# Self-attention: the high part of the attended values ahead of the keys' rounding, the low part between two quantisations

### What does this kernel compute?

```python
B, N, D, H, DH = 64, 256, 256, 16, 16      # as the inputs are drawn
def _fq(x, delta, zp, n_bits):
    xi = round(x / delta) + zp
    return (clip(xi, 0.0, 2.0 ** n_bits - 1.0) - zp) * delta
h1 = _ln(x, ln1_g, ln1_b)
q, k, v = h1 @ wq, h1 @ wk, h1 @ wv        # then split into H heads
sim = einsum(_fq(q, dq, 128., 8), _fq(k, dk, 128., 8)) * SCALE
attn = softmax(sim)
out = einsum(_fq(attn, dw, 0., 8), _fq(v, dv, 128., 8))
x = out @ wo + bo + x
```

### Which lines change?

In ScalarE's list `high_o` of element t-2 goes from behind the exponential of unit 4 to ahead of `round_k`, which stands between the exponentials of units 3 and 4. In VectorE's list `low_o` of t-2 goes from behind the quantisation of unit 2 of element t-1 to ahead of it. No operation is added, removed or altered.

```diff
@@ ScalarE: emit
                         round_q(t + 1, j + 1)
                     if cur:
                         exp(t, j, 3)
-                    if prep:
-                        round_k(t + 1, j + 1)
-                    if cur:
-                        exp(t, j, 4)
                     if done:
                         high_o(t - 2, j - 2)
+                    if prep:
+                        round_k(t + 1, j + 1)
+                    if cur:
+                        exp(t, j, 4)
                     if prep:
                         widen_q(t + 1, j + 1)
                     if cur:
@@ VectorE: emit
                     if quant:
                         quantise(t - 1, j - 1, 0)
                         quantise(t - 1, j - 1, 1)
-                        quantise(t - 1, j - 1, 2)
                     if done:
                         low_o(t - 2, j - 2)
                     if quant:
+                        quantise(t - 1, j - 1, 2)
                         quantise(t - 1, j - 1, 3)
```

More of the change, by code:

```diff
@@ L582, in emit @@
                         exp(t, j, 3)
+                    if done:
+                        high_o(t - 2, j - 2)
                     if prep:
@@ L586, in emit @@
                         exp(t, j, 4)
-                    if done:
-                        high_o(t - 2, j - 2)
                     if prep:
```

### Where does the old version spend its time?

How to read it: one execution, slowest core, us unless ns; L and a number is a source line. 1 busy time by engine, 2 the same in 40 slices (tenths; PEclk the granted TensorE clock), 3 DMA queues, 4 the chain that set the end, 5 groups by cost and what they waited for, 6 DMA issues and landing times. The chain is left out here.

```text
span 3088.5 us, 86891 instructions
## 1 busy us (share of the span) xinstructions
PE 2923.1 (95%) x32844; PEld 2059.4 (67%) x32844; DVE 2491.2 (81%) x5061; ACT 2040.1 (66%) x3749; POOL 1618.2 (52%) x1966
## 2 busy tenths in 40 slices
PE   7999999999999689999999799999999999999995
PEld 4666666666666478878888556666666666666663
DVE  5999999999999678888888667777777777777764
ACT  6888888888888366777776445555555555555553
POOL 6777777777777456676666423333333333333222
PEclk9999999999999799999999899999999999999996
DMA  2111111011110131212121200000000000000000
GB/s 87 36 36 37 36 36 36 31 35 36 36 36 30 37 91 57 65 57 65 61 62 57 76 18 26 33 32 33 32 33 33 33 33 27 31 32 24 19 17 28
DMA packets 92230, 125.09 MB, mean 41 GB/s; under 512 B 32173, under 2 KB 42152, under 8 KB 91432
## 3 DMA queue, kind: packets, MB, share of 16 engines
q1 hardware_dynamic: 91816, 119.54, 11.9%
HBM read 69.12 MB, written 50.33 MB: 39 GB/s over the span
## 5 line engine op out<-in xcount | busy, mean ns | idle before, releaser
L527 ACT ACTIVATE a_e<-a_scores_ps,pre_mul_score 128x1024 f32<-128x1024 f32 x512 | 575.4, 1124 | 141.9 <-PE a_scores_ps L330 141.7
L715 DVE TENSOR_TENSOR a_p<-a_e,a_spread_ps 128x1024 uint8<-128x1024 f32 x512 | 597.9, 1211 | 84.4 <-PE a_spread_ps L357 84.4
L793 POOL TENSOR_TENSOR a_folded<-a_e 128x512 f32<-128x512 f32 x384 | 480.5, 1274 | 78.1 <-DVE a_z L703 53.6
L1969 ACT ACTIVATE ff_gate<-ff_g_ps,last_bias_g 128x512 f32<-128x512 f32 x256 | 175.7, 686 | 316.3 <-PE ff_g_ps L141 312.1
L2027 DVE SCALAR_TENSOR_TENSOR ff_u<-ff_a_ps,last_bias_a,ff_gate 128x512 f32<-128x512 f32 x256 | 190.5, 744 | 200.8 <-PE ff_a_ps L141 119.0
L1261 ACT ACTIVATE a_e<-a_scores_ps,pre_mul_score 128x512 f32<-128x512 f32 x320 | 214.8, 691 | 150.8 <-PE a_scores_ps L1133 145.7
L141 PE MATMUL ff_out_ps<-last_w_hi,ff_u_lo 128*128 128x256 f16 x1024 | 280.3, 274 | 0.0
L141 PE MATMUL ff_out_ps<-last_w_lo,ff_u_hi 128*128 128x256 f16 x1024 | 280.3, 274 | 0.0
L141 PE MATMUL ff_out_ps<-last_w_hi,ff_u_hi 128*128 128x256 f16 x1024 | 280.3, 274 | 0.0
L2309 POOL TENSOR_TENSOR ff_rstd<-ff_var_eps,last_half_power 128x4 f32<-128x4 f32 x32 | 32.3, 1008 | 450.5 <-DVE ff_part_total L2156 351.6
L1396 DVE TENSOR_TENSOR a_p<-a_e,a_spread_ps 128x512 uint8<-128x512 f32 x320 | 214.0, 687 | 30.7 <-PE a_spread_ps L1182 30.4
(11 more groups left out here) (323 smaller groups left out, 8600.3 us busy)
## 6 DMA issues: line engine op xcount, KB each, us to landing
a_xs<-x_dram SPq DMA_DIRECT2D x64, 256.0 KB, 2.8
x<-a_y SPq DMA_DIRECT2D x64, 256.0 KB, 2.6
a_x_ring<-x SPq DMA_DIRECT2D x64, 256.0 KB, 2.7
x<-a_x_ring SPq DMA_DIRECT2D x64, 256.0 KB, 2.8
last_x<-x SPq DMA_DIRECT2D x32, 512.0 KB, 3.6
out_dram<-ff_z_wide SPq DMA_DIRECT2D x32, 512.0 KB, 2.8
a_ctx<-ctx_turned_dram SPq DMA_DIRECT2D x64, 77.0 KB, 2.6
ff_ctx<-ctx_dram SPq DMA_DIRECT2D x32, 154.0 KB
```

The lines of the kernel that those rows point to most:

```text
L527: nc.scalar.activation(e[:, j % 2, u], scores_ps, ACT.Exp, scale=score_mul[:, 0:1]).then_inc(s["exp_out"], 1)
L715: nc.vector.tensor_tensor(p_bytes[u], e[:, j % 2, u], spread_ps[u % 2][:].unsqueeze(2).to_broadcast([P, HU, TT, N]), ALU.mult).then_inc(s[ ...
L793: nc.gpsimd.tensor_tensor(folded[:, u], e[:, j % 2, u, :, 0], e[:, j % 2, u, :, 1], ALU.add).then_inc(s["fold_out"], 1)
L1969: nc.scalar.activation(gate[:, f % 2], g_ps[f % 2][:], ACT.Gelu, bias=bias_g[:, f:f + 1], scale=1.0 / (SZ * SW)).then_inc(s["gate_out"], 1)
```

### How fast was the old version?

| | |
|---|---|
| median of 3 runs | 3089.22 us (3088.31 to 3089.75) |
| profiled execution | 3090.32 us, span 3088.5 us |
| busy over the span | TensorE 95%, VectorE 81%, ScalarE 66%, GpSimd 52% |
| 400 to 700 us (self-attention), busy | TensorE 292.0, VectorE 272.3, ScalarE 260.3, GpSimd 229.7 us |
| granted TensorE clock, 400 to 700 us | 1.00 of full speed |

### Faster or slower?

The kernel needs nearly the same time, 0.45% more.

The changed kernel takes 3105.19 us (median of 5 runs, 3103.14 to 3107.68), against 3089.22 us before (median of 5 runs, 3088.30 to 3095.73). The medians lie 16 us apart. The ratio over all the runs is 1.0045, with an interval of 1.0034 to 1.0057, which is 11 to 18 us. The profiled execution has a span of 3105.9 us.

What follows compares the result with a forecast made beforehand. It took a closed ring through VectorE, GpSimd's split and the spread matmul to bound each block, unshortened by the change. Net +0.06 us per block on TensorE and ScalarE, times 64, added about 4 us: 3093 us, within 3086 to 3108.

Steps and rivals of the forecast that it cites:

- The sum behind 3093 us: Over 64 blocks, net +0.06 us each on TensorE and ScalarE, about 4 us in all; VectorE's later quantisation mostly absorbed.
- the one case priced for that term, 3113 us: VectorE's later fourth quantisation not absorbed: 0.38 us in each of 64 blocks, 24 us, giving 3113 us.
- The delay of the exponential: On ScalarE, o_hi ahead of the fifth exponential: its 0.63 us less 0.14 overlap makes that exponential about 0.48 us later.
- The scores of unit 5: On TensorE, they would start near 514.52 instead of 514.07, after the later fifth exponential.
- TensorE's new idle time: Ahead of the scores of unit 5, TensorE would stand idle for 0.45 us.
- The exponential of unit 5 hardly moves: On ScalarE, this exponential would hardly start later, since o_hi no longer stands ahead of it.
- The net on the ring of TensorE and ScalarE: Transpose and spread of unit 3 go 0.45 us later, values matmuls gain 0.39 back: +0.06 us per block.
- the 0.39 us gained back: On TensorE, the gap between the spread of unit 3 and the values matmuls goes, with low_o one quantisation earlier.
- I expect this mostly absorbed: On VectorE, the fourth quantisation starts up to 0.4 us later, mostly absorbed because the first quantisation can also drift later.

### Why was the prediction right in its direction and four times too small?

It forecast 3093 us, that is +4 us, within 3086 to 3108; measured were 3105.19 us, +16 us. The time lies inside the range, 3 us below its upper end, but not where most weight was put: a time within 0.2% was given 0.50, and one slower by over 0.2%, which came, 0.38. The range held by its width. The sum behind 3093 us lacked the term that made most of the loss, and the one case priced for that term, 3113 us, lay above the range.

The main cause of the measured outcome: with the high part of the attended values ahead of the keys' rounding, ScalarE starts the fifth exponential, that of unit 4, 0.48 us later (a unit is two heads; each has its scores, exponential, spread and quantisation). On TensorE the delay passes through the scores of unit 5 to the spread of unit 3. From there it passes over VectorE, through the fourth quantisation and the low part of z (the normalised input, transposed for a later element), back to TensorE's output projection, which must wait for the PSUM bank that the low part of z reads. Each block grows from 15.79 to 16.02 us, and 64 x 0.233 = 14.9 us. Moving the projection behind one more spread, with nothing else of the changed kernel altered, brought the time back to 3089.34 us, and the same exchange on the kernel before changed nothing (3090.79 us, against 3090.70). Moving the transpose of z behind the spread of unit 3 instead brought the changed kernel to 3088.74 us.

- The delay of the exponential, put at 0.48 us from durations and overlaps, was right: from the fourth exponential's start to the fifth's it took 1.89 us before and 2.37 after. The scores of unit 5 were forecast 0.45 later and came 0.49 later against the fourth exponential (3.09 to 3.58). TensorE's new idle time ahead of them, also put at 0.45, shows as 0.30 us on the matmuls and 0.58 on their weight load, where 0.25 stood before.
- "The exponential of unit 5 hardly moves" did not hold: it starts 507.29 - 503.19 = 4.10 us behind the fourth exponential, against 514.87 - 510.98 = 3.89 before. No loss is traced to it.
- The net on the ring of TensorE and ScalarE, forecast as +0.06 us, was right in size: from the fourth exponential to the values matmuls (the matmuls with the flattened values) it grew by 0.08 us in one block and by 0.05 in the median of all, and in the two kernels with the projection or the transpose moved, in which the way over VectorE was opened, a block took 15.82 us, 0.03 more than before.
- The reason given for the 0.39 us gained back was wrong in the main. The forecast said that the early low part removes the wait of the values matmuls. With the ScalarE half alone and the low part in its old place, they started 0.29 us behind the spread of unit 3, against 0.64 before and 0.22 with the whole change, and the time was 3107.77 us. The wait was room between an early spread and the low part; a later spread fills it. So about 0.07 us came from the early low part, the block was no shorter for it (16.02 against 16.03 us), and the right net came by luck: most of what was booked as a gain was a delay that did not reach the values matmuls in any case.
- The step that failed is "I expect this mostly absorbed". The forecast saw that the fourth quantisation would start up to 0.4 us later (it did, by 0.35 against the values matmuls), and looked for slack only where VectorE's list begins again, at the first quantisation of the next block. It didn't follow what stands directly behind the fourth quantisation. There the low part of z had none: the projection began 0.22 us after its end before and 0.21 after. The term was taken as about 0 and measured 0.21 us a block. The absorption that it hoped for did exist on VectorE: once the projection stood behind one more spread, the first quantisation drifted 0.22 us later against the values matmuls and a block took 15.82 us. In the changed kernel the way over the low part of z came first.
- The worst case, 0.38 us in each block and 3113 us, named this same fourth quantisation, but all of its delay. It came to about half of that: the projection came 0.35 us later, but the scores of unit 7 behind it only 0.21, since before they had waited for an exponential and not for the projection.

About 1 us of the 16 lies outside the blocks' growth. That is less than the runs of one kernel differ by (3103.14 to 3107.68), and it was not looked into.

### What carries over to other kernels?

When an operation is moved ahead on an engine with a list in fixed order, follow the one that it delays from engine to engine until a wait shows slack in the trace, and check each hop for it: the distance from the end of one to the start of the next. A distance that stays the same small one in every block and in kernels where all around it moved (here 0.21 to 0.22 us) points to no slack, even when no wait is listed there. A wait that vanishes is no gain where the work ahead of it has only become later. And when two engines' lists are reordered together, each half is to be costed alone: here the ScalarE half alone gave all of the loss (3107.77 us), and adding the VectorE half to it changed nothing that could be measured.

### What was unexpected?

The binding wait was not listed under its cause. In the kernel before, the output projection at 501.68 shows no idle time at all ahead of it, and in the changed kernel its 0.36 us on the weight load and 0.21 us on the matmul are put down to "issue", though in five of the six kernels the projection began 0.21 or 0.22 us after the low part of z ended. In the sixth, the kernel before with the projection behind one more spread, it was 0.43 (502.56 - 502.13), and this is what slack looks like. It waits for several engines at once (both parts of the attended values, the low part of z, the keys' rounding, the residual). The Trainium skill, Perfetto Trace Analysis, section Identifying Dependency Chains, says that instructions that wait on several engines may have separate semaphore instructions put ahead of them that carry the further conditions; the "issue" label here is in keeping with that, but no run shows it by itself. For such an instruction the list of waits is no proof that nothing is waited for; the program's list of waits and the distances have to be read beside it.
